# A wait for landed gathers, once per iteration, in a two-round graph kernel

**Trace summary.** How to read it: one execution, slowest core, us unless ns; L and a number is a source line. 1 busy time by engine, 2 the same in 40 slices (tenths; PEclk the granted TensorE clock), 3 DMA queues, 4 the chain that set the end, 5 groups by cost and what they waited for, 6 DMA issues and landing times. The chain is left out here.

```text
span 7588.9 us, 76890 instructions
## 1 busy us (share of the span) xinstructions
PE 4146.3 (55%) x22648; PEld 3390.5 (45%) x22648; DVE 3931.5 (52%) x7203; ACT 1419.0 (19%) x3513; POOL 4594.5 (61%) x4789
## 2 busy tenths in 40 slices
PE   6443233333336454333333435666678888888888
PEld 3232222223333333222223334555567777777776
DVE  4554343333224677666655655333345555555578
ACT  2000000000002000000000002444444443444413
POOL 4666666666665566666666664666655555555523
PEclk8676666665557666666665677667678888888899
DMA  7211111111224211111112222222245555555577
GB/s 256 81 47 47 47 46 46 47 46 51 58 57 161 95 46 47 46 47 46 47 46 60 79 79 85 89 90 89 90 135 173 166 165 168 167 169 166 167 235 223
DMA packets 448916, 760.17 MB, mean 100 GB/s; under 512 B 106558, under 2 KB 208512, under 8 KB 447778
## 3 DMA queue, kind: packets, MB, share of 16 engines
q1 hardware_dynamic: 297924, 433.80, 18.7%
q0 software_dynamic: 150592, 321.58, 14.6%
HBM read 542.21 MB, written 212.75 MB: 99 GB/s over the span
## 5 line engine op out<-in xcount | busy, mean ns | idle before, releaser
L604 POOL DMA_INDIRECT edge_rows<-messages,msg_idx x1472 | 1401.9, 952 | 681.6 <-issue 425.7
L665 POOL DMA_INDIRECT sorted_rows<-edge_rows,msg_idx x784 | 758.3, 967 | 575.6 <-DVE edge_rows L1454 360.2
L665 POOL DMA_INDIRECT sorted_rows<-buf_a,msg_idx x784 | 758.0, 967 | 563.2 <-DVE buf_a L1454 327.7
L1668 PE MATMUL banks<-w_types,h_stage 128*128 128x512 f32 x320 | 300.0, 1036 | 1346.1 <-ACT h_stage L724 1080.1
L604 POOL DMA_INDIRECT buf_a<-messages,msg_idx x747 | 711.9, 953 | 376.6 <-issue 215.9
L604 POOL DMA_INDIRECT buf_x<-messages,msg_idx x747 | 713.3, 955 | 362.3 <-issue 218.7
L1851 PE MATMUL banks<-work,buf_a 128*128 128x128 f32 x5640 | 833.0, 314 | 100.7 <-issue 63.4
L1851 PEld LDWEIGHTS banks<-work,buf_a 128*128 128x128 f32 x5640 | 803.3, 228 | 140.0 <-issue 132.6
L1876 PE MATMUL banks<-wf,work 128*128 128x128 f32 x3136 | 631.8, 340 | 207.1 <-issue 203.0
L1077 DVE TENSOR_TENSOR buf_a<-buf_a,banks 128x128 f32 x371 | 106.3, 287 | 1137.3 <-remote 1009.1
L1668 PEld LDWEIGHTS banks<-w_types,h_stage 128*128 128x128 f32 x320 | 73.1, 284 | 1386.3 <-ACT h_stage L724 1107.6
(11 more groups left out here) (212 smaller groups left out, 7447.0 us busy)
## 6 DMA issues: line engine op xcount, KB each, us to landing
buf_a<-sorted_rows SPq DMA_DIRECT2D x705, 288.0 KB
messages<-work SPq DMA_DIRECT2D x196, 320.0 KB
buf_a<-dst_rows SPq DMA_DIRECT2D x198, 256.0 KB
buf_a<-in_attr SPq DMA_DIRECT2D x198, 128.0 KB
buf_a<-h_in SPq DMA_DIRECT2D x396, 64.0 KB
edge_rows<-messages,msg_idx POOLq DMA_INDIRECT x1472
sorted_rows<-edge_rows,msg_idx POOLq DMA_INDIRECT x784
sorted_rows<-buf_a,msg_idx POOLq DMA_INDIRECT x784
```

The costliest lines, as they stand in the source:

```text
L604: nc.gpsimd.indirect_dma_start(gathered[p][h][:, t, :], None, source, bass.IndirectOffsetOnAxis(ap=msg_idx[:, half * HALF_TILES + t:half * ...
L665: nc.gpsimd.indirect_dma_start(sorted_rows, bass.IndirectOffsetOnAxis(ap=places[:, column:column + 1], axis=0), msg_halves[2 * u + h][:, t ...
L1668: nc.tensor.matmul(ps_raw[:, 0:WIDE], h_stage[:, t % 2, :], w_types[p][:, 0:WIDE], start=True, stop=True)
```

**Old kernel.**

| what | value |
|---|---|
| median of 3 runs | 7569.31 us |
| the profiled execution's own time | 7590.75 us |
| its span | 7588.9 us |
| Pool busy | 4594.5 us (61%) |
| PE busy | 4146.3 us (55%) |
| VectorE busy | 3931.5 us (52%) |
| gathers of line 604, both rounds | 2966, started from 226.4 to 4628.9 us |
| queue q0, software_dynamic | 150592 packets, 321.58 MB, 14.6% of 16 engines |
| queues q8 and q14, instruction | 185 and 215 packets, 3.03 and 1.76 MB |

**Reference program.**

```python
def _round(x, w, b, gamma, beta, src, dst, etype):
    h = jax.nn.relu(_bn(x, gamma, beta))
    h = jnp.einsum('nd,od->no', h, w) + b
    h3 = h.reshape(N, T, D)
    msg = h3[src, etype]
    return jax.ops.segment_sum(msg, dst, num_segments=N)
...
x = _layernorm(x + rounds(x) + x, axis=-1)            # two rounds and the residual
...
h = x @ W_in
W_ij = (ssp(f_ij[:, 0, :] @ Wf1 + bf1) @ Wf2 + bf2) * f_ij_cutoff
out = jax.ops.segment_sum(h[idx_j] * W_ij, idx_i, num_segments=N)
x = _layernorm(x + ssp(out @ Wo1 + bo1) @ Wo2 + bo2, axis=-1)
```

**Change tried.** In front of every even half but the first of a round (92 times in each of the two rounds), Pool waits until both groups of the half that it issued just before have landed (the semaphore of the second group, to the count of that half). Nothing else is changed.

```diff
@@ -600,6 +600,9 @@
                     h = half % GATHER_SLOTS
                     if half >= 2 * RAW_ITERS[p] + GATHER_SLOTS:
                         pool.wait_ge(s_agg[p], half + (1 - 2 * RAW_ITERS[p] - GATHER_SLOTS))
+                    if half % 2 == 0 and half > 2 * RAW_ITERS[p]:
+                        earlier = (half - 1) % GATHER_SLOTS
+                        pool.wait_ge(s_gather[earlier][1], gathers(p, earlier, 1, (half - 1) // GATHER_SLOTS))
                     for t in range(LAST_TILES if half == 2 * ITERS - 1 else HALF_TILES):
                         nc.gpsimd.indirect_dma_start(
                             gathered[p][h][:, t, :], None, source,
```

**Predicted.** Pool's issue of gathers was taken to bound the kernel where the change acts. Old waits saved 483 us, pauses cost 276 us: net 207 us, 7362 us; with some old waits left, forecast 7400 us, range 7310 to 7640 us.

**Effect.** The kernel needs nearly the same time, 0.20% more.

With the wait the kernel takes 7589.04 us (median of 26 runs) beside 7575.33 us for the kernel before on the same chips: a ratio of 1.0020, 95% interval 1.0014 to 1.0026, some 15 us more. The forecast was 7400 us, 2.3% less.

A forecast was written before the change was run, and what follows sets the result against it.

The forecast's parts named there:

- Pool's gathers bound both rounds: Where the change acts, Pool's issue of 2966 gathers, 0.95 us each and 0.30 us to the next, bounds the kernel.
- PE is held by something that gets through only when Pool pauses, perhaps its instructions: In both rounds, PE's instruction transfers were guessed held behind the gathers; Pool idled 527.2 us in 146 unnamed waits.
- each pause also lets PE go on, and the old waits go: In both rounds, PE is never held over 22 us, less than four slots cover; 483 us of old waits saved.
- The price of a pause: In front of 184 halves, each pause costs 1.5 us on the path, 276 us in all.
- The other side: 1.8 us is too short for what holds PE; old waits stay, pauses add, near 7750 us; slower: 0.27.

**Why the prediction was wrong.**

**The main cause.** The pauses took the place of Pool's waits for PE's sums and did not shorten what causes those waits. With the change Pool pauses 184 times, 2.05 us in the median, and its idle time between gathers is 519 us in place of 502 us: 204 us more in front of the halves that got a pause, 203 us less in front of the others. That is why the kernel took 7589.04 us, 0.2% more than before, and not 7400 us. The time lies inside the stated range (7310 to 7640 us), but by the width of the range; no case of the forecast leads to it. The waits come from the lateness of PE's results: of 160 transposed tiles that PE hands to ScalarE, 111 arrived over 1 us after PE was done before the change (1260 us together), and 106 after it (1158 us). Pool is up to four halves ahead and runs into the wait for a sum only when its slots are full; a pause makes it arrive there later by as much, and the wait is shorter by as much. With pauses of 0.85 us, or with half as many of 2.11 us, the idle time stayed at 500 and 510 us too. This has a limit: with 92 pauses of 3.65 us it was 620 us, and only about a quarter of the added pause was swallowed.

**That Pool's gathers bound both rounds: read rightly, with one limit.** 2966 gathers at 1.26 us from start to start and 502 us of waits do make up the 4224 us of the two rounds. But the forecast treated a wait saved as time saved. In these stretches Pool's pace was also that of PE's late results, and a pause could only trade one for the other.

**"PE is held by something that gets through only when Pool pauses, perhaps its instructions": half right.** The gathers do delay something, but by the traces it is the news of PE's work, not PE's start and not its instructions. In the stretch of the kernel before from 1037 to 1055 us no packet of an instruction queue ran, PE's rows had ended at 1037.4, and three engines heard of it at 1055.2 within 0.2 us. PE's answer to ScalarE was never late, 0.05 us in each of 160 cases, which a PE short of instructions couldn't give. That the gathers cause it was shown by leaving out six of eight: the late handovers fell from 111 to 2, both in the part of a round where no gather is left out, and the kernel took 5679.25 us. With Pool clearing a scratch tile in place of the missing gathers they were again 2, and Pool's waits for sums were 36.7 us, so it isn't a Pool that is merely busy. With all gathers but a quarter of the bytes in each, the kernel took 7571.35 us with 107 late handovers, so it isn't the data. Nor does a late result wait for a pause: 39 of the 111 before the change arrived in the middle of the stream.

**The step that failed: "each pause also lets PE go on, and the old waits go".** The prediction took 483 us off for it, and counted on PE never being held over 22 us; with the change a tile was still up to 32.6 us late. A stop of Pool does not reliably end the lateness. Before the change, stops of Pool with a turned tile on its way let it arrive 3.9 us after the stop began, in the median of the 66 that did (16 didn't), and most pauses end after 2.3 us. (Many of these older stops end because PE's news arrives, so 3.9 us is no measure of how long a stop must be.) With the change 75 of the 184 pauses fell in such a time, and 33 of them ended with the tile still on its way. One stood from 1023.65 to 1025.90 us with a tile turned at 1022.5, and the tile arrived at 1049.19. But a long stop is no cure. With 92 stops of some 4 us, 37 met a late tile and only 7 failed to let it through, yet 97 handovers of 160 were still late and the kernel was 1.67% slower: a stop of Pool costs on the path whatever isn't swallowed.

**The price of a pause: sized wrong.** The forecast took 1.5 us (1.63 us to the landing, 0.2 us to restart, less the usual 0.30 us between gathers); it was 2.05 us. The landing was right and the restart was not. In one pause of the kernel after, PE and Pool waited for the same landing:

```profile
1800.45 0.95 POOL L607 DMA_INDIRECT buf_x<-messages,msg_idx  x1 [0.30 <-issue]
...
1803.01 1.22 PE L1735 MATMUL banks<-x_onehot,buf_x 128*128 128x128 f32 x4 [2.80 <-DMA buf_x<-messages,msg_idx]
1803.72 0.95 POOL L607 DMA_INDIRECT edge_rows<-messages,msg_idx  x1 [2.32 <-DMA buf_x<-messages,msg_idx]
```

The last gather was issued until 1801.40, PE started 1.61 us later, and Pool's next gather shows 0.71 us after PE. Pool knew of the landing no later than PE: the trace has the wait as an instruction of Pool's own, which ends at 1803.01. From the end of this instruction to the next gather it is 0.72 us in the median of the 184 pauses, and never less. The old waits stood in the gather itself, and in the kernel before the gather started 0.26 us after the semaphore was raised (median of 140). 184 times 2.05 us is 377 us, not 276 us. The Trainium skill, "DMA: Bandwidth & Descriptors", "Anatomy of one DMA — SWDGE (gpsimd) path", gives about 2.0 us of fixed time for a DMA that Pool issues, most of it the receipt of the write. The trace is near it: in this example 1.61 us counted from the end of the issue, 2.56 us from its start. Even with the right price the forecast would have been a gain of some 100 us, so this is the smaller error.

**The other side.** It was forecast at 7750 us as old waits left whole with the pauses on top. The old waits did give way, which kept the kernel at 7589 us. The forecast had two cases, pauses that cure and pauses that are added, and left out the third, pauses that are swallowed.

**What stays open.** Why a stream of small gathers makes PE's semaphore updates late is not shown: only that it takes the full stream of gathers, not a Pool busy with clears and not many bytes. Whether it is the making of the descriptors, the DMAs that run, their landing signals, or how closely the gathers follow one another was not separated. Nor is it shown why the short pauses were swallowed nearly whole and a longer one in part. The runs with gathers left out and with fewer bytes are single runs; the first two differ from the kernel before by over 1000 us, the last lies among its runs (7564 to 7576 us).

**What to carry to other kernels.**

An idle time that a change can take away is a gain only if what ends it comes earlier. A pause put in front of a wait for a late event takes that wait's place and buys nothing: here nearly whole for pauses of up to 2 us, in part for 3.65 us. Before pausing a stream to let something else through, look at the stops that already happen and at what comes through in them: here 16 of 82 let no tile through, and those that did took 3.9 us in the median against a pause of 2.3 us. And when several engines wake within 0.2 us of each other, compare their wake time with the end of the producer's row: if the producer was long done, making it faster won't help. Leaving out gathers did (5679.25 us with two of eight), but that leaves out rows that the sums need, so it shows what is at stake and is no remedy.

**What the runs showed of the hardware that was not expected.**

- The semaphore updates of matmuls whose rows had ended reached ScalarE, VectorE and Pool late while Pool issued an indirect DMA every 1.26 us: 111 of 160 handovers to ScalarE took over 1 us, up to 29.6 us, and 2 of 160 with a quarter of the gathers. The profile mostly shows such a wait as "remote".
- The other way nothing was late: PE's matmul started 0.05 us after ScalarE's row ended in all 160 cases of the same kernel.
- Rows of 128 B in place of 512 B changed neither the issue of a gather (955 ns against 952 ns, the medians of those into edge_rows) nor the kernel's time (7571.35 us, one run, against 7572.14 us).
- After the same landing Pool's next gather started 0.71 us later than PE's matmul (1803.72 and 1803.01 us), while after PE's sum Pool started 0.13 us after VectorE (1055.30 and 1055.17 us in the kernel before). The added wait is an instruction of its own in the trace, and the gather behind it starts 0.72 us after its end (median of 184); a wait that a gather carries itself let it start 0.26 us after the update (median of 140).
